# A four-block token tower on one core: one pass for the two normalisations of the second block, and another order of planning

**Trace summary.** How to read it: one execution, slowest core, us unless ns; L and a number is a source line. 1 busy time by engine, 2 the same in 40 slices (tenths; PEclk the granted TensorE clock), 3 DMA queues, 4 the chain that set the end, 5 groups by cost and what they waited for, 6 DMA issues and landing times.

```text
span 997.3 us, 12299 instructions
## 1 busy us (share of the span) xinstructions
PE 765.4 (77%) x4874; PEld 302.6 (30%) x4874; DVE 563.2 (56%) x940; ACT 420.8 (42%) x484; POOL 214.0 (21%) x227
## 2 busy tenths in 40 slices
PE   0656866625888866877768899999899798898993
PEld 0214411214422232334454332333233233232220
DVE  0105488453366878656785665555555655566463
ACT  0102499801344644343324345445364353443441
POOL 9205477323213231110020200000000000201022
PEclk9857799965599978777858779999899899997997
DMA  9991000040000000000000000000000000000000
GB/s 246 264 255 43 1 1 1 1 85 1 0 1 1 1 1 2 1 1 1 1 1 1 1 0 1 1 1 1 0 2 1 1 1 1 1 12 1 12 11 11
DMA packets 13881, 24.04 MB, mean 24 GB/s; under 512 B 10281, under 2 KB 10839, under 8 KB 12672
## 3 DMA queue, kind: packets, MB, share of 16 engines
q1 hardware_dynamic: 7968, 15.47, 6.3%
q0 software_dynamic: 2512, 6.31, 2.5%
q10 hardware_dynamic: 3344, 1.47, 0.7%
HBM read 21.15 MB, written 2.10 MB: 23 GB/s over the span
## 4 chain that ended last, share of the span: by engine, by line
PE 42%; DVE 17%; issue 5%; ACT 4%; POOL 0%; DVEq 0%; POOLq 0%; ACTq 0%
PE PS L823 12%; PE PS L859 11%; PE PS L840 3%; DVE BIG L886 3%; ACT BIG L871 2%; PE PS L1359 2%; PE PS L1337 2%; PE PS L1388 1%; PE PS L1193 1%; PE PS L1348 1%; PE PS L893 1%; PE PS L969 1%; PE PS L855 1%; PE PS L983 1%; DVE XA L643 1%
## 5 line engine op out<-in xcount | busy, mean ns | idle before, releaser
L886 DVE TENSOR_TENSOR BIG<-BIG,PS 128x1024 f32<-128x1024 f32 x144 | 175.6, 1219 | 210.7 <-PE PS L840 188.1
L871 ACT ACTIVATE BIG<-PS,p_b 128x1024 f32<-128x1024 f32 x176 | 196.2, 1115 | 211.2 <-PE PS L823 210.7
L823 PE MATMUL PS<-XM,p_w 64*128 64x512 f32 x704 | 213.1, 678 | 10.6 <-ACT BIG L871 10.6
L859 PE MATMUL PS<-BIG,p_w 128*64 128x512 f32 x704 | 201.9, 653 | 5.8 <-DVE BIG L904 5.4
L638 POOL TENSOR_SCALAR SMALL<-SMALL 128x8 f32<-128x8 f32 x20 | 4.3, 216 | 392.4 <-DVE SMALL L634 392.3
L823 PEld LDWEIGHTS PS<-XM,p_w 64*128 64x128 f32 x704 | 61.1, 199 | 71.8 <-ACT BIG L871 41.5
L354 DVE TENSOR_TENSOR BIG<-XT,PS 128x256 f32<-128x256 f32 (+2 forms) x96 | 63.0, 726 | 27.7 <-ACT XT L318 16.9
L859 PEld LDWEIGHTS PS<-BIG,p_w 128*64 128x64 f32 x704 | 36.1, 140 | 137.7 <-issue 108.9
L328 ACT ACTIVATE BIG<-BIG 128x512 f32<-128x512 f32 (+1 forms) x64 | 74.4, 1254 | 0.0
L282 PE MATMUL PS<-BIG,p_w 128*32 128x512 f32 (+3 forms) x512 | 48.1, 480 | 29.1 <-ACT BIG L328 29.1
L392 POOL TENSOR_TENSOR BIG<-XT 128x768 f32<-128x768 f32 (+1 forms) x32 | 54.0, 1691 | 30.2 <-PE PS L282 19.1
(11 more groups left out here) (296 smaller groups left out, 1003.5 us busy)
## 6 DMA issues: line engine op xcount, KB each, us to landing
BIG<-in_x SPq DMA_DIRECT2D x8, 1568.0 KB, 21.3
p_w<-in_w POOLq DMA_DIRECT2D x2, 1024.0 KB, 51.0
p_w<-in_w POOLq DMA_DIRECT2D x3, 512.0 KB, 55.3
h_scratch<-H SPq DMA_DIRECT2D x8, 128.0 KB, 2.3
out<-H SPq DMA_DIRECT2D x8, 128.0 KB, 2.5
p_w<-in_w POOLq DMA_DIRECT2D x2, 256.0 KB, 25.3
H<-h_scratch SPq DMA_DIRECT2D x2, 256.0 KB, 5.1
H<-h_scratch ACTq DMA_DIRECT2D x2, 256.0 KB, 6.0
```

The source lines that it names most:

```text
L823: ins = nc.tensor.matmul(PS[:, ZB + b, :], w[f"w1_{n}"][r, c * P:(c + 1) * P], XM[r, g * 512:(g + 1) * 512], start=True, stop=True)
L859: ins = nc.tensor.matmul(PS[64 * b:64 * b + 64, YB, :], w[f"w2_{n}"][:, c, :], HW[:, k % 2, b * 512:(b + 1) * 512], start=n == 0 and c == ...
L871: nc.scalar.activation(HB[:, k % 2, :], z, GELU[n], bias=w[f"b1_{n}"][:, c:c + 1]).then_inc(s_hact, 1)
L886: nc.vector.tensor_tensor(HW[:, k % 2, :], HB[:, k % 2, :], spread_w, ALU.mult).then_inc(s_scaled, 1)
```

**Old kernel.**

| | before |
|---|---|
| median of 3 runs | 990.92 us (990.2 to 998.08) |
| the profiled execution | 999.0 us, its span 997.3 us |
| PE busy | 765.4 us (77%) |
| DVE busy | 563.2 us (56%) |
| ACT busy | 420.8 us (42%) |
| POOL busy | 214.0 us (21%) |
| share of the chain that ended last | PE 42%, DVE 17%, issue 5%, ACT 4% |
| granted TensorE clock, mean | 0.858 |

**Computes.**

```python
h = h + _L2_attn_ref(_layernorm(h), time_w, time_mix_k, ..., Wo)   # time mixing
h = h + _L2_ffn_ref(_layernorm(h), Wr, br, ln_g, ln_b, W1, b1, W2, b2)
# inside _L2_ffn_ref, as the kernel computes it:
#   x      = the layer-normed h
#   logits = x @ Wr + br               -> the two largest, softmax of the two
#   y      = layernorm(x) * ln_g[e] + ln_b[e]
#   out    = sum over the two experts of weight * (gelu(y @ W1[e] + b1[e]) @ W2[e] + b2[e])
```

**Patch.** In block 2 the second normalisation is no longer a pass over the tokens. The centred tokens have zero mean after the first normalisation, so the second one only divides by another number per token, worked out on GpSimd on tiles of 128 by 8 (`twice_normed`). The tokens are scaled once by the product of the two factors, transposed once into XM, and the logits are computed from these and multiplied by the inner deviation (`s_inner`) before the router's bias is added. The mixer of block 2 becomes two slots shorter, and MIXED_AT goes from 22 to 20. Apart from that, the planner sorts threads of the same kind by group first and block second, for all blocks.

```diff
--- before.py
+++ after.py
@@ -434,7 +434,7 @@
 
         BLOCKS = [(n, g) for n in range(4) for g in range(MG)]
         FINISH = (14, 8, 8, 9)
-        TOKENS_AT, MIXED_AT = (0, 11, 21, 23), (0, 15, 22, 27)
+        MIXED_AT = (0, 15, 20, 27)
         SPACING = (0, 4, 4, 8)
 
 
@@ -445,13 +445,13 @@
                   1: [(0, "x", 1, 1), (1, "g", 1, 2), (1, "v", 1, 2), (2, "s", 2, 3), (4, "p", 1, 5), (5, "o", 2, 6),
                       (10, "tokens", 1, 11), (11, "logits", 2, 12), (14, "weights", 1, 15)],
                   2: [(0, "x", 1, 1), (1, "k", 2, 3), (3, "v", 2, 4), (5, "c", 1, 6), (8, "w", 1, 9), (9, "r", 1, 10), (10, "o", 2, 11),
-                      (15, "t", 1, 16), (16, "logits", 2, 17), (20, "tokens", 1, 21), (21, "weights", 1, 22)],
+                      (15, "tokens", 1, 16), (16, "logits", 2, 17), (19, "weights", 1, 20)],
                   3: [(0, "x", 1, 1)]
                   + [(at + o, f"{name}{b}{k}", 2, at + o + 1) for b, at in enumerate((1, 9))
                      for o, name, k in ((0, "q", 0), (1, "q", 1), (2, "s", 0), (3, "z", 0), (4, "s", 1), (5, "z", 1))]
                   + [(at + o, f"{name}{b}", 1, at + o + 1) for b, at in enumerate((1, 9)) for o, name in ((6, "r"), (7, "o"))]
                   + [(22, "tokens", 1, 23), (23, "logits", 2, 24), (26, "weights", 1, 27)]}
-        LENGTH = {"setup": 5, "finish": 15, 1: 16, 2: 23, 3: 28}
+        LENGTH = {"setup": 5, "finish": 15, 1: 16, 2: 21, 3: 28}
         RING = (5, 6, 7)
 
         def plan():
@@ -481,7 +481,7 @@
                             if not any(x[0] == n and x[2] == g for x in going):
                                 going.append([n, n, g, 0])
                                 newest = t
-                for thread in sorted(going, key=lambda x: (x[0] != "finish", x[0] != "setup", x[1], x[2])):
+                for thread in sorted(going, key=lambda x: (x[0] != "finish", x[0] != "setup", x[2], x[1])):
                     kind, n, g, o = thread
                     for b in RING:
                         if held[b] is not None and held[b][0] == (kind, n, g) and held[b][1] <= o:
@@ -595,7 +595,7 @@
         fin2 = {x: sem(f"finish2_{x}") for x in LNAMES}
         s_affine, s_hsum, s_final = sem("affine_done"), sem("h_summed"), sem("output_in_h")
         lnm = [None] + [{x: sem(f"mixer{n}_ln_{x}") for x in LNAMES} for n in (1, 2, 3)]
-        ln4 = {x: sem(f"mixer2_ln4_{x}") for x in LNAMES}
+        s_inner = sem("inner_norm_deviation")
         ROUTE = ("gap", "tanh", "split", "oh")
         route = [None] + [{x: sem(f"route{n}_{x}") for x in ROUTE} for n in (1, 2, 3)]
         s_exp, s_recip, s_recip2 = sem("a1_exped"), sem("a1_divisors"), sem("a2_divisors")
@@ -637,6 +637,21 @@
             p.wait_ge(S["var"], i + 1)
             pool_chain.link(p, nc.gpsimd.tensor_scalar(stat(st, 3, g), stat(st, 2, g), 1.0 / D, EPS, ALU.mult, ALU.add))
             nc.gpsimd.tensor_tensor(stat(st, 3, g), stat(st, 3, g), HALFPOW[:, 0:8], ALU.pow).then_inc(S["rstd"], 1)
+
+        def twice_normed(p, S, g, st):
+
+            total, var, rstd = (stat(st, i, g) for i in (0, 2, 3))
+            L = lambda ins: pool_chain.link(p, ins)
+            p.wait_ge(S["var"], g + 1)
+            L(nc.gpsimd.tensor_scalar(var, var, 1.0 / D, None, ALU.mult))
+            L(nc.gpsimd.tensor_scalar(rstd, var, EPS, None, ALU.add))
+            L(nc.gpsimd.tensor_tensor(rstd, rstd, HALFPOW[:, 0:8], ALU.pow))
+            L(nc.gpsimd.tensor_tensor(total, rstd, rstd, ALU.mult))
+            L(nc.gpsimd.tensor_tensor(total, total, var, ALU.mult))
+            L(nc.gpsimd.tensor_scalar(total, total, EPS, None, ALU.add))
+            L(nc.gpsimd.tensor_tensor(var, total, HALFPOW[:, 0:8], ALU.pow))
+            nc.gpsimd.tensor_tensor(rstd, rstd, var, ALU.mult).then_inc(S["rstd"], 1)
+            nc.gpsimd.tensor_tensor(total, total, var, ALU.mult).then_inc(s_inner, 1)
 
         def ln_scale(v, S, i, g, dst, st):
             v.wait_ge(S["rstd"], i + 1)
@@ -991,15 +1006,22 @@
                 t = [RT[:, i, 8 * g:8 * g + 8, :] for i in range(8)]
             return t, [RV[:, i, 8 * g:8 * g + 8] for i in range(12)]
 
-        def route_first(v, n, g):
+        def route_first(v, n, g, deviation=None):
             E = NE[n]
             t, r = route_views(n, g)
             x = ring.wait_filled(v, ("logits", n, g))
+            lg = t[0].rearrange("p (i b) e -> p b i e", b=2)
             rb = w[f"rb_{n}"][:, :].unsqueeze(1).unsqueeze(1).broadcast_to([P, 2, 4, E])
-            nc.vector.tensor_tensor(t[0].rearrange("p (i b) e -> p b i e", b=2),
-                                    PS[:, x:x + 2, 0:4 * E].rearrange("p b (i e) -> p b i e", e=E), rb, ALU.add
-                                    ).then_inc(ring.drain(("logits", n, g)), 1)
-            ring.wait_drained(v, ("logits", n, g))
+            out_of = PS[:, x:x + 2, 0:4 * E].rearrange("p b (i e) -> p b i e", e=E)
+            if deviation is None:
+                nc.vector.tensor_tensor(lg, out_of, rb, ALU.add).then_inc(ring.drain(("logits", n, g)), 1)
+                ring.wait_drained(v, ("logits", n, g))
+            else:
+                v.wait_ge(s_inner, g + 1)
+                each = deviation.rearrange("p (i b) -> p b i", b=2).unsqueeze(3).broadcast_to([P, 2, 4, E])
+                nc.vector.tensor_tensor(lg, out_of, each, ALU.mult).then_inc(ring.drain(("logits", n, g)), 1)
+                ring.wait_drained(v, ("logits", n, g))
+                dve_chain.link(v, nc.vector.tensor_tensor(lg, lg, rb, ALU.add))
             top2_first(v, route[n]["gap"], t[0], t, r, P, 8, E)
 
         def route_tanh(s, n, g):
@@ -1219,14 +1241,11 @@
                         ins.then_inc(ring.filled[x + b], 1)
             yield 15
             pe.wait_ge(lnm[2]["out"], g + 1)
-            transpose_tokens(pe, ("t", 2, g), XA, g)
+            transpose_tokens(pe, ("tokens", 2, g), XC, g)
             yield 16
-            ring.wait_drained(pe, ("t", 2, g))
-            route_logits(pe, 2, g, XP)
-            yield 20
-            pe.wait_ge(ln4["out"], g + 1)
-            transpose_tokens(pe, ("tokens", 2, g), XC, g)
-            yield 21
+            ring.wait_drained(pe, ("tokens", 2, g))
+            route_logits(pe, 2, g, XM[:, block(g, 512)])
+            yield 19
             route_weights(pe, 2, g)
 
         def a2_act(s, g):
@@ -1246,14 +1265,10 @@
             yield 13
             ln_square(s, lnm[2], g, g, square_scratch(2, g))
             yield 16
-            copy_bank(s, ("t", 2, g), XP)
+            copy_bank(s, ("tokens", 2, g), XM[:, block(g, 512)])
             yield 18
-            s.wait_ge(lnm[2]["var"], g + 1)
-            ln_square(s, ln4, g, g, square_scratch(2, g))
             route_tanh(s, 2, g)
-            yield 21
-            copy_bank(s, ("tokens", 2, g), XM[:, block(g, 512)])
-            yield 22
+            yield 20
             route_copy(s, 2, g)
 
         def a2_dve(v, g):
@@ -1292,18 +1307,11 @@
             yield 13
             ln_var(v, lnm[2], g, g, square_scratch(2, g), LNS)
             yield 15
-            ln_scale(v, lnm[2], g, g, tiles(XA, g), LNS)
-            v.wait_ge(lnm[2]["out"], g + 1)
-            yield 16
-            ln_head(v, ln4, g, g, tiles(XA, g), LNS)
+            ln_scale(v, lnm[2], g, g, tiles(XC, g), LNS)
             yield 17
-            route_first(v, 2, g)
+            route_first(v, 2, g, stat(LNS, 0, g))
             yield 18
-            ln_var(v, ln4, g, g, square_scratch(2, g), LNS)
-            yield 19
             route_second(v, 2, g)
-            yield 20
-            ln_scale(v, ln4, g, g, tiles(XC, g), LNS)
 
         def a2_pool(p, g):
             XS = tile3(piece(2, g, 1))
@@ -1311,9 +1319,7 @@
             ring.wait_drained(p, ("x", 2, g))
             nc.gpsimd.memset(XS[:, :, 0:1], 0.0).then_inc(s_zero, 1)
             yield 14
-            ln_rstd(p, lnm[2], g, g, LNS)
-            yield 19
-            ln_rstd(p, ln4, g, g, LNS)
+            twice_normed(p, lnm[2], g, LNS)
 
 
         def wide(g):
```

**Outcome.** Run time went down by 0.79%.

Over 20 executions each, the changed kernel takes 983.78 us (median) and the kernel before 989.77 us, a difference of 6.0 us; the ratio is 0.9921, with a 95% interval of 0.9892 to 0.995, which would be 7.8 us. The ratio compares fast runs with fast runs and so leaves out 7 of the changed kernel's 20 executions, those from 992.1 to 996.7 us; over all 20 of each kernel the means are 3.9 us apart (986.5 and 990.4). The fastest executions are 977.45 and 985.01 us. The profiled execution of the changed kernel is the fastest of its 20 (977.45 us); its span is 975.7 us and the mean granted clock 0.877. Executions of one kernel are not granted the same clock: the profile of before that is shown above is one of its longest (999.0 us), so a second profile of the unchanged kernel (987.74 us, span 986.0, one of its shorter executions) is set beside it wherever stages are compared.

The account below looks back on a forecast made before the run. The bound was taken to be a 49.5 us hole in expert steps before block 2, waiting for group 0's mixer. The terms 8.5 - 5.5 + 3.5 + 1.5 + 2 gave about 10 us: 981 us, range 968 to 992.

Parts of the forecast that it names:

- the order of planning: Ahead of block 2: sorting by group lets group 0 take banks before block 1's groups 2 and 3, gaining 2 us.
- what comes back later: Between later steps: two thirds of the work in the removed slots belongs to other groups and returns, costing about 5.5 us.
- VectorE's work: Block 2's mixer: of 9 us of VectorE passes removed, 1.5 us counted as gain, since VectorE idles during the steps.
- the one for two slots: Mixer of group 0, block 2: two slots fewer at about 4.2 us bring the first step forward by about 8.5 us.
- the transposes: Block 2's mixer: four sets of transposes gone for good, 3.5 us of TensorE, all on the path.
- The prediction's adverse case: Later groups' mixers delayed, new hole before their steps, longer GpSimd chain stalls VectorE: about 1001 us; slower by over 1%: 0.12.
- its longer chain: GpSimd, variance to scale: a second power and some five small operations add about 3 us, expected to be mostly hidden.

**Why the prediction was right in size and wrong in its terms.**

The prediction was 981 us (968 to 992); measured were 983.8 us (989.8 before) and a ratio of 0.9921. The total holds. The sum under it does not: the terms for the order of planning, for what comes back later and for VectorE's work were too small, the one for two slots was too large, and they made up for each other. That the total came out is in part luck.

**The main cause.** TensorE is busy for 86% of the stage in question, and the change lets nearly the same work run at a higher clock; it does not remove idle time. Between the first step of block 1 and the first of block 3 TensorE was idle for 55.5 us before and for 57.5 after, and busy for 329.7 and 320.6 us, while the mean granted clock rose from 0.88 to 0.90. Of these 9.1 us about 3.4 are the four sets of second transposes that are gone (0.94, 1.11, 0.66 and 0.66 us before); the rest is put down to the clock. With the new order of planning alone, the same number of products as before and 58.5 us of idle time, TensorE's busy time in the stage still fell by 6.5 us, and the kernel took 983.0 us, a ratio of 0.9905. In the hole ahead of block 2, the stretch without expert steps, a product of the mixer takes 417 ns, at half clock (1.2 of 2.4 GHz); among the expert steps, where the mean clock is 0.96, 30 of 32 such products take 272 with the new order alone. The hole got smaller, and with the new order alone 109 products moved from the stretch ahead of block 2's first step, clock 0.76, into the one behind it, clock 0.96. The Trainium skill (TensorE: Matmul & The Clock Gate, "What's actually happening") says that the clock is one of two rates and follows how busy the engine has lately been, and that the lower one is the default. The trace agrees in the two rates. It adds that TensorE had no long pause: from 500 to 525 us before it was busy for 16.1 of 25 us at a clock of 0.57, with small products and waits of at most 3 us between them. These readings rest on one profile of each kernel, and two profiles of the unchanged kernel differ by 9.4 us in TensorE's busy time in the stage; the second, faster one is used here, so the comparison does not lean on its dips. The fastest executions say the same: 977.5 us with the change, 985.0 without.

**The hole.** The prediction had the first step of block 2 come forward by 8.5 us for the two slots and 2 for the order. It came forward by 25.1 us (158.5 to 133.4 us behind the first step of block 1). The order does most of it: alone it brings 19.4 us, six slots of the plan, since the mixer of group 0 of block 2 stands still for want of a bank in one slot and no longer in seven, in three of which group 3 of block 1 held one. The step that failed is the 2 us for the order: it was taken from no row, and counting the slots in the plan would have given it.

**What comes back.** Of the time won ahead of block 2, 5.5 us were predicted to be lost again later, 18.0 measured (226.7 to 244.7 us from block 2's first step to block 3's). The share was judged by the two slots that the prediction had in view, where in the end eight went. Both terms grew together, and their difference is 7.1 us.

**The work that is gone.** Forecast were 3.5 us for the transposes and 1.5 for VectorE. The fused normalisation alone, in unchanged slots, took 982.2 us, a ratio of 0.9901; with VectorE's four passes per group put back as idle work the ratio was 0.998. By these two ratios, each against the kernel before on its own chip, putting VectorE's passes back costs about 8 us and not 1.5. The step that failed is that VectorE idles during the steps and so most of its work is free: with the passes back TensorE's idle time in the stage rose from 58.1 to 63.5 us. A share of busy time does not tell this; a wait does. Where the fused work gains its time in the first place is less clear: against the second profile of the unchanged kernel the stage was 3.3 us shorter, TensorE's busy time 6.0 us less (3.4 of them the transposes) and its idle time not less but 2.6 us more. So the price of the passes is shown, and the way by which taking them out of this kernel acts, through waits or through the clock, is not.

**The two slots.** Taking two slots out of the mixer was to bring 8.5 - 5.5 = 3 us. With the old order and the fused work it cost time instead: 997.8 us without the two slots, 982.2 with them. The first step of block 2 came forward by 3.7 us and not by 8.5, and the stretch behind it was 17.4 us longer, at a clock of 0.93 against 0.98. One bank was placed by hand in that run, and what share that has is open; so is what the two slots do under the new order, where no run separates them. The prediction's adverse case was another: the new order opening a hole ahead of a later group. A piece of that did come, in block 1, where the pause ahead of group 3's steps grew from 26.5 to 36.0 us, but it was outweighed.

**GpSimd.** That its longer chain is mostly hidden was right. It takes 5.6 us from the start of its first operation to the end of its eighth, the one that gives the scale, in one group of the trace, against 1.9 us for the chain with a single power, and VectorE waits 4.7 us for it in all groups together; with one power instead of two, which leaves the second normalisation out, the ratio was 0.992 (0.9889 to 0.995), that of the whole change.

**What stays open.** By ratios the new order alone (0.9905) and the fused work alone in unchanged slots (0.9901) give about 1% each and the whole change 0.8%, on another set of executions. In single profiles they nearly add: the stage takes 385.2 us before, 381.7 with the order, 381.9 with the fused work and 378.1 with both. How often an execution drops to the lower clock differs from kernel to kernel and between two sets of executions of one kernel, and it weighs as much as either part. Nine of the changed kernel's 20 executions took 991.1 to 996.7 us at a mean clock of 0.856 to 0.865, the other eleven 977.5 to 984.2 at 0.869 to 0.879; with the fused work and two slots less in the old order it was ten of twelve at the low clock, with the order alone one of eight. Two profiles of the unchanged kernel differ by 8.5 us in group 0 of block 2 alone, all of it TensorE's busy time at 0.77 or 0.92. Four extra products in TensorE's pauses, about 4 us of work, made the kernel before 0.3% faster. That the clock sets the time of the same products is shown; why the dips come less often in one arrangement than in another is not.

**What to carry to other kernels.**

Before a hole in the work of TensorE is priced by its idle time, look at the granted clock inside it: where it is near a half, the work in the hole costs more (here 417 ns for a product that takes 272 elsewhere), and it can be worth moving it next to dense work even if no idle time goes away. Where a plan is made by code, count its slots for each part of a change before forecasting; but slots are not time, and here, with the same work, the plan with 225 slots was 16 us slower than the one with 227. An engine that is half idle and serves the critical engine is not free: its work is priced by what waits for it, and here four idle passes per group on VectorE, 56% busy, took back about 0.8%. Where executions of one kernel differ by their clock as much as the change is worth, compare many of them, and do not read a gain from one profile of each.

**What the runs showed of the hardware.**

That work added can shorten a kernel: four products of about 1 us on TensorE, in its waits, gave a ratio of 0.9968 (0.994 to 0.9996), and the spread fell from 15.4 us over 23 executions to 4.7 us over twelve. And that the granted clock can stand at a half while TensorE counts as busy: from 500 to 510 us before the window shows the clock at 0.50 and TensorE busy for 8.4 of 10 us, and a product that takes 272 ns elsewhere takes 417 here. So a high busy share does not say that the clock is up.

```profile
500.00:510.00 10.00, 8.36 (x64) 7.19 (x62) 6.86 (x21) 1.32 (x3) 2.10 (x3) 0.50 0.00 0
```
